# One exponential over three banks of key scores, in place of one over two banks and one over the third

## The diff under test

The two exponentials of a head pair become one over all three banks. It starts when the last bank of key scores is done, and signals once. The key scores of banks 0 and 1 of the next pair, and `weigh`, wait for that one signal; the counts are halved accordingly.

```diff
             def key_scores(b, s, t, banks, first):
...
                 if not (first and t == 0):
-                    pe.wait_ge(p_ready, 2 * n - 1 + (banks[0] == 2))
+                    pe.wait_ge(p_ready, n)
...
             def weigh(b, s, t, first):
                 n = PAIRS * b + t
-                pe.wait_ge(p_ready, 2 * n + 2)
+                pe.wait_ge(p_ready, n + 1)
...
             def exps(b, t, first):
                 n = PAIRS * b + t
-                act.wait_ge(t_done, 2 * n + 1)
+                act.wait_ge(t_done, 2 * n + 2)
                 if not (first and t < 2):
                     act.wait_ge(pv_done, n - 1)
-                act.activation(pT[:, t % 2, 0:2 * TB * ROWS].rearrange("p (k w) -> p k w", k=2), sT_ps[:, 0:2, 0:TB * ROWS], ACT.Exp).then_inc(p_ready, 1)
-                act.wait_ge(t_done, 2 * n + 2)
-                act.activation(pT[:, t % 2, 2 * TB * ROWS:], sT_ps[:, 2, 0:TB * ROWS], ACT.Exp).then_inc(p_ready, 1)
+                act.activation(pT[:, t % 2, :].rearrange("p (k w) -> p k w", k=SB), sT_ps[:, :, 0:TB * ROWS], ACT.Exp).then_inc(p_ready, 1)
```

## The program it belongs to

```python
qh, kh, vh = split(q), split(k), split(v)            # 16 heads of 8
scores = einsum('bhqd,bhkd->bhqk', qh * DH**-0.5, kh)
scores = where(mask[:, None] == 0, -1e9, scores)     # layer 0 only
probs  = softmax(scores, axis=-1)
out    = einsum('bhqk,bhkd->bhqd', probs, vh)
```

## Baseline

| what | value |
|---|---|
| median of 3 runs | 2658.96 us (2658.0 to 2663.61) |
| profiled execution, own time | 2651.87 us |
| span of its trace | 2650.1 us |
| PE, DVE, ACT, POOL busy | 87%, 61%, 52%, 31% |
| granted TensorE clock, mean | 0.94 |
| layer 1, PE waits for context rows (`x_ctxT`) | 63.4 us, 30 times |
| layer 1, PE waits with `select` for ScalarE's copy of `pv` | 30.2 us, 31 times |
| layer 0, PE waits with `turn_maxima` for VectorE's `mpart` | 48.1 us, 25 times |

### Its profile

One profiled execution on the slowest core, in us unless ns is written; L12 is line 12 of the kernel. 1 busy time (PEld: TensorE's weight loads), 2 busy tenths in 40 slices (PEclk: granted clock), 3 DMA queues, 4 the chain that ended last, 5 costly groups with the idle time before them and its releaser, 6 DMA issues. The chain is left out here.

```text
span 2650.1 us, 77419 instructions
## 1 busy us (share of the span) xinstructions
PE 2310.1 (87%) x30994; PEld 1596.6 (60%) x30996; DVE 1625.4 (61%) x4479; ACT 1371.1 (52%) x2346; POOL 821.4 (31%) x686
## 2 busy tenths in 40 slices
PE   4899999999999999979969588898888888887998
PEld 2566666666666666658844366566666666664554
DVE  3767766766776777647734566666666666664122
ACT  1455555555555555532321366566666666664443
POOL 4444444444444444206510321122122122110000
PEclk7899999999999999979969799999999999998999
DMA  5444444444444444210000434434433533441000
GB/s 156 125 121 125 121 125 125 125 125 125 118 123 119 120 120 125 73 30 1 0 16 28 105 99 122 110 95 116 119 94 101 133 97 101 115 103 65 1 0 14
DMA packets 86930, 247.46 MB, mean 93 GB/s; under 512 B 17488, under 2 KB 19344, under 8 KB 86288
## 3 DMA queue, kind: packets, MB, share of 16 engines
q1 hardware_dynamic: 86672, 243.43, 35.5%
HBM read 91.92 MB, written 0.92 MB: 35 GB/s over the span
## 5 line engine op out<-in xcount | busy, mean ns | idle before, releaser
L826 DVE CUSTOM_DVE_ANT_0 p_scratch<-p_row_ps,p_maskb 128x500 f32<-128x500 f32 x768 | 503.7, 673 | 324.0 <-issue 315.5
L828 DVE TENSOR_REDUCE p_mxp<-p_row_ps 128x1 f32<-128x500 f32 x768 | 498.9, 674 | 311.1 <-PE p_row_ps L552 310.5
L552 PE MATMUL p_row_ps<-p_kpack,p_qpack 128*128 128x500 bf16 x1536 | 560.4, 389 | 45.0 <-DVE p_mxp L828 20.7
L575 PEld LDWEIGHTS p_sT_ps<-p_qpack,p_kpack 128*128 128x128 bf16 (+1 forms) x6144 | 460.5, 104 | 215.4 <-issue 81.4
L575 PE MATMUL p_sT_ps<-p_qpack,p_kpack 128*128 128x112 bf16 (+1 forms) x6144 | 571.7, 219 | 3.9 <-ACT p_qpack L746 2.1
L718 ACT ACTIVATE p_pT<-p_sT_ps 128x896 f32<-128x896 f32 x512 | 468.2, 914 | 167.2 <-PE p_sT_ps L575 158.0
L463 POOL TENSOR_TENSOR p_kpart<-p_krest,p_zero 128x500 bf16<-128x500 f32 x192 | 197.0, 1026 | 915.5 <-DVE p_krest L851 915.5
L591 PE MATMUL p_pv_ps<-p_pT,p_vx 128*32 128x112 f32 (+1 forms) x12288 | 412.1, 268 | 0.9 <-ACT p_pT L720 0.8
L591 PEld LDWEIGHTS p_pv_ps<-p_pT,p_vx 128*32 128x32 f32 (+1 forms) x12288 | 286.3, 111 | 49.9 <-issue 2.6
L571 PE MATMUL p_sT_ps<-p_pen,identb 128*128 128x448 bf16 (+2 forms) x1024 | 299.9, 321 | 2.0 <-ACT p_qpack L746 1.9
L508 PE MATMUL p_m_ps<-x_ctxT,x_wk 128*128 128x500 f32 x384 | 209.1, 627 | 87.5 <-DMA x_ctxT<-in_ctxT 63.4
(11 more groups left out here) (208 smaller groups left out, 2627.7 us busy)
## 6 DMA issues: line engine op xcount, KB each, us to landing
p_kpack<-p_kpart SPq DMA_DIRECT2D x768, 187.5 KB, 4.0
x_ctxT<-in_ctxT SPq DMA_DIRECT2D x60, 750.0 KB, 6.2
p_maskb<-in_mask SPq DMA_DIRECT2D x64, 328.1 KB
p_maskT<-in_maskT SPq DMA_DIRECT2D x32, 336.0 KB, 6.3
e_w<-in_w SPq DMA_DIRECT2D x2, 2048.0 KB, 10.4
x_ctxT<-in_ctxT SPq DMA_DIRECT2D x2, 1500.0 KB, 6.3
p_kpack<-p_ones SPq DMA_DIRECT2D x8, 375.0 KB, 5.9
p_qsel<-in_qsel SPq DMA_DIRECT2D x1, 1536.0 KB, 6.8
```

What stands on the lines that cost most here:

```text
L552: pe.matmul(row_ps[:, (SB * t + k) % 2, 0:SW], qpack[:, s, t, :, :].rearrange("x h q -> x (h q)"), kpack[:, s, t, k * SW:(k + 1) * SW], st ...
L575: mm = pe.matmul(sT_ps[0:m, k, c:c + ROWS].rearrange("x (h q) -> x h q", q=T), kpack[:, s, t, j * KC:j * KC + m], qpack[:, s, t, :, 0:T], ...
L826: dve.tensor_tensor_reduce(scratch[:, turn, :], bank, maskb[:, s, k * SW:(k + 1) * SW].bitcast(F32), 1.0, -3.0e38, ALU.add, ALU.max, mxp[: ...
L828: dve.tensor_reduce(mxp[:, t, k:k + 1], bank, AX.X, ALU.max).then_inc(s_taken, 1)
```

## A guess before measuring

The prediction took TensorE, busy 87% of the span, to bound the cross attention. Delays of 26 us in layer 0 and 8 us in layer 1 made 34 us over 2659 us: 2693 us, range 2672 to 2712.

## Measured

Slower: a run takes 0.64% more time than it did.

The change makes the kernel slower: 2678.2 us (median of 4 runs, 2674.38 to 2678.46) against 2659.78 us before (4 runs). The ratio is 1.0064, with a 95% interval from 1.0047 to 1.0081, so 18.4 us by the medians, or 0.5 to 0.8%.

What follows compares the result with a forecast made beforehand.

Steps and rivals of the forecast that it cites:

- three terms of the sum: Delays of TensorE's key scores: into layer 0's slot 7, after its slot 0, and in layer 1's slot 1; 34 us together.
- 18.6 us before slot 7 of layer 0: Nothing lies between there, so the next key scores were to start about 0.6 us late in each of 31 batch elements.
- 8 us after slot 0: Maxima copies, for which slot 1's key scores wait, were to start 0.25 us late per batch element, in each layer.
- only two places: In layer 0, keys, values or queries hide the later end in most slots, but not into slot 7 or after slot 0.
- The exponential of 1.29 us: On ScalarE, one exponential over 1344 columns was to take about 1.29 us: 0.83 ns a column over a fixed 170 ns.
- It starts only where the short exponential started, and so ends about 0.75 us later: On ScalarE, the whole 1.29 us was to begin at the short exponential's old start, ending about 0.75 us later.
- both terms of layer 0: The delays into slot 7 and after slot 0: 0.85 us a batch element, times 31, 26 us.
- Layer 1's slot 7 hides its delay: The delay there was to disappear in the 0.60 us for which row scores 1 wait for VectorE anyway.
- ScalarE's saving is off the path: Merging was to save ScalarE some 170 ns a pair, 87 us in all, without shortening the path, since ScalarE has room.
- The waits that were to take up delays: Layer 1's wait for context rows was to swallow whatever else arose in its slots 4 to 7.
- its strongest way to no change: TensorE's waits, for VectorE in layer 0's slot 4 and context rows in layer 1, absorb all delays: 2659 us; within 0.2%, chance 0.08.

## Looking back

### Why the prediction was right in its direction and too high in its size

The prediction was slower, 2693 us, 34 us over the time before; measured were 2678.2 us, 18.4 us over it. The direction and the kind of cause were right: the merged exponential ends later, and TensorE waits. None of the three terms of the sum came out at its size: 18.6 us before slot 7 of layer 0 came out as 2.2 us, and 8 us after slot 0 came out at nothing in either layer. Two waits that the sum left out cost 15 us in their place. So the direction was earned, and that the time lies within the range of 2672 to 2712 us is in good part luck.

**The main cause**, which the prediction left out: in layer 0, `select` in slot 6 (TensorE's matmuls that gather the heads' outputs of a batch element) waits for ScalarE's copy of `pv` (what `weigh` made), and that copy stands behind slot 5's exponential in ScalarE's order. Before, the short exponential ended while `weigh` was still running, and the copy started as soon as `weigh` was done. The single one of 1.29 us outlasts `weigh`. `select` starts 2.05 us after the start of `weigh` in place of 1.72, 31 x 0.33 = 10.2 us, and the wait for the copy grew from 8.6 to 23.3 us. With the single exponential in this slot of layer 0 alone and two everywhere else, the kernel took 2674.66 us, 15 us more than before; with two in this slot alone and the single one everywhere else it took 2671.31 us, 7 us less than with the whole change. The step that failed is the sentence that in layer 0 only two places don't hide the later end. It asked what lies between the exponential and the next key scores, and not what else stands behind the exponential on ScalarE.

**The exponential of 1.29 us**: right, 1291 ns on all 512. The page "ScalarE: Activation LUTs" of the Trainium skill, section "What ACT_TABLE_LOAD costs", gives 186 ns + 0.833 ns a column for an ACTIVATE with immediate scale and bias; the trace agrees within 2% for 1344 columns (an estimate of 1306 ns by the page, 1291 ns here).

**"It starts only where the short exponential started, and so ends about 0.75 us later"**: wrong, and both terms of layer 0 rest on it. In layer 0's slots 6 and 0 the short exponential wasn't waiting for its scores. It stood behind the long one: before, it started 0.32 us after the start of `weigh`. The single one has nothing ahead of it and starts 0.11 us after the start of `weigh`.

- After slot 0 the forecast was 0.25 us a batch element, 8 us in each layer. It came out at nothing: slot 0 to slot 1 took 3.75 us in layer 0 before and after. The exponential ends just as the maxima are ready to be copied. The timeline of layer 0 before, and then after (start us, duration us):

```profile
703.81 0.79 PE L591 MATMUL p_pv_ps<-p_pT,p_vx 128*32 128x112 f32 x24
...
705.15 0.72 ACT L746 ACTIVATE p_qpack<-p_m_ps 2x224 bf16<-2x224 f32 x2 [0.48 <-PE p_m_ps L540]
```
```profile
714.94 0.79 PE L591 MATMUL p_pv_ps<-p_pT,p_vx 128*32 128x112 f32 x24
715.04 1.29 ACT L718 ACTIVATE p_pT<-p_sT_ps 128x1344 f32<-128x1344 f32 x1 [0.69 <-PE p_sT_ps L575]
...
716.28 0.72 ACT L744 ACTIVATE p_qpack<-p_m_ps 2x224 bf16<-2x224 f32 x2
```

From the start of `weigh` to the copy it is 1.34 us in both (703.81 to 705.15, 714.94 to 716.28). In layer 1 the median of slot 0 to slot 1 is 3.19 us in both traces; the mean, in which waits for context rows count, went from 3.43 to 3.50 us.

- Into slot 7 of layer 0 the forecast was 0.6 us a batch element, 18.6 us. Measured were 0.07 us from slot 6's `weigh` to slot 7's (medians, 2.86 to 2.93 us), 2.2 us in all. The timeline before, and then after:

```profile
696.73 0.79 PE L591 MATMUL p_pv_ps<-p_pT,p_vx 128*32 128x112 f32 x24
...
697.88 0.35 PE L571 MATMUL p_sT_ps<-p_pen,identb 128*128 128x448 bf16 x1
...
698.88 0.39 PE L552 MATMUL p_row_ps<-p_kpack,p_qpack 128*128 128x500 bf16 x1
```
```profile
606.01 0.79 PE L591 MATMUL p_pv_ps<-p_pT,p_vx 128*32 128x112 f32 x24
606.12 1.29 ACT L718 ACTIVATE p_pT<-p_sT_ps 128x1344 f32<-128x1344 f32 x1 [2.67 <-PE p_sT_ps L575]
...
607.46 0.10 PEld L571 LDWEIGHTS p_sT_ps<-p_pen,identb 128*128 128x128 bf16 x1 [0.62 <-ACT p_pT L718]
...
608.24 0.37 PE L552 MATMUL p_row_ps<-p_kpack,p_qpack 128*128 128x500 bf16 x1
```

The key scores do wait for the exponential, 0.62 us by the weight load. But they start only about 0.3 us later against `weigh` than before (1.45 us after its start, 1.15 before), and row scores 1 follow them after 0.78 us, where before they followed after 1.0 us: there they waited for VectorE besides (0.23 us by the weight load at 698.88). The key scores' delay fills that wait. The prediction saw this in layer 1's slot 7 and not in layer 0's.

**Layer 1's slot 7 hides its delay**: right. Slot 6 to slot 7 took 2.82 us (median) before and after, and the waits of row scores for VectorE there fell from 18.7 us to 8.8 us.

**Layer 1 pays nothing at `select`**: not forecast by name, but so it came: `select` starts 2.29 us after the start of slot 5's `weigh` before and 2.24 us after. The copy of the queries keeps ScalarE busy ahead of the exponentials. The timeline of layer 1's slot 5 before, and then after:

```profile
2055.37 1.10 ACT L739 ACTIVATE p_qpack<-p_m_ps 64x448 bf16<-64x448 f32 x2 [0.21 <-PE p_m_ps L531]
...
2056.11 0.79 PE L591 MATMUL p_pv_ps<-p_pT,p_vx 128*32 128x112 f32 x24
...
2056.49 0.92 ACT L718 ACTIVATE p_pT<-p_sT_ps 128x896 f32<-128x896 f32 x1
```
```profile
2073.53 0.54 ACT L737 ACTIVATE p_qpack<-p_m_ps 64x448 bf16<-64x448 f32 x1
2073.71 0.79 PE L591 MATMUL p_pv_ps<-p_pT,p_vx 128*32 128x112 f32 x24
...
2074.09 1.29 ACT L718 ACTIVATE p_pT<-p_sT_ps 128x1344 f32<-128x1344 f32 x1
```

Both kernels start their exponentials only when these copies end (2056.47 before, 2074.07 after), 0.38 us after the start of `weigh`, and one instruction then ends a little sooner than two.

**The tail**: not forecast. After the last batch element no row scores lie between, and the next key scores wait for the whole exponential. That costs 2.9 us in layer 0 and 1.9 us in layer 1; with two exponentials for the last five pairs of each layer and the single one elsewhere, both are gone from the trace, and that kernel took 2675.18 us.

**ScalarE's saving is off the path**: right. Its busy time fell by 31 us (not by the 87 us of the forecast), and the time rose. The Trainium skill says in "Perfetto Trace Analysis", section "Optimizing Scalar/DVE Operations", that larger operations help where the engine is saturated, and else: "If Scalar/Vector aren't saturated, but are causing bubbles on other engines, breaking up instructions may allow work to be completed sooner." This case's traces agree: ScalarE is busy 52% of the span before and 50% after, and the bubble before `select` grew with the merged instruction.

**The waits that were to take up delays**: the forecast left the rest of layer 1's delays to its wait for context rows, and its strongest way to no change was that this wait and `turn_maxima`'s for VectorE in layer 0 would take up all. Neither shrank: the first took 63.4 us before and 67.2 after, the second 64.6 and 64.5.

Of the 20.2 us by which the two cross attentions grew in the traces, `select` (10.2), the tails (4.8) and slot 7 (2.2) make 17.2. Most of the rest lies in layer 0's slot 4 to slot 5, where the mean went from 6.94 to 6.98 us (1.3 us in all), and in layer 1 around the wait for context rows. In the traces of the two kernels that have two exponentials throughout layer 1 this wait is 63.4 and 64.7 us, and in those of the four others 66.9 to 70.6 us. That points to the change, but with one trace of each kernel it isn't shown. What the rest comes from stays open: with two exponentials both in slot 5 of layer 0 and in the tails, the kernel took 2667.36 us, still 8 us more than before.

### What to carry to other kernels

Before two instructions are merged, look at everything that stands behind them in the same engine's order, and not only at what waits for their output: here a copy of 0.54 us, for which TensorE waits, cost 10.2 us by the traces, more than the score banks that are held longer (4.8 us in the tails and 2.2 us before slot 7). Read also what the second of the two was waiting for: where it waited for the first and not for its data, the merged one starts sooner than it did, and the later end is smaller than its length says. And ask of every delay whether the engine that it hits would have waited there anyway.

### What the runs showed of the hardware that was not expected

Two exponentials in a row overlap on ScalarE by about 0.1 us: the long one of 0.92 us began at 590.38 and the short one at 591.19, 0.11 us before the long one's recorded end. So the pair takes about 1.35 us from start to end, and merging saves some 60 ns of elapsed time where both have their data, not 165. ScalarE's busy time, which counts the overlap once, fell by 31 us and not by 84 (512 x 165 ns).
